# A fused adapter and transformer block: earlier Gelu table loads, a reordered first output projection, and one v projection moved

### Which function is being tuned?

```python
# adapter, its two weights made per batch from h_lang
down = relu(einsum('bld,bnd->bln', x, Wd + dWd[b]) + bd)
x = x + einsum('bln,bdn->bld', down, Wu + dWu[b]) + bu
# block, g1 b1 g2 b2 a1 a2 made per batch
h = layernorm(x) * g1 + b1
q, k, v = split(h @ W_qkv.T + b_qkv)          # 16 heads of 16
o = softmax(q @ k.T / 4) @ v
x = x + (o @ W_o.T + b_o) * a1
h = layernorm(x) * g2 + b2                      # 256 -> 1024 -> 256
x = x + (gelu_tanh(h @ W_f1.T + b_f1) @ W_f2.T + b_f2) * a2
```

### What does the change do?

Three orders are changed. In periods 1 to 7 ScalarE's Gelu table is loaded ahead of the last copy of head outputs instead of behind it. The output projection of batch 0 uses the order that the one of batch 7 had: all products with the high part of oT, then, after a wait for the low part, those with the low part. Both halves of batch 7's v are projected ahead of period 1; in place of the second half behind the first scores stand four filler matmuls, and ScalarE copies that v after the second exponential of the period instead of the fourth.

```diff
@@ ScalarE, inside the loop over heads n and behind it
-                    if i == 1 and n == 3:
+                    if i == 1 and n == 1:
                         copy_v(B - 1, ACC)
+                if i >= 1:
+                    table(ACT.Gelu_apprx_tanh)
                 copy_o(i, 1)
                 c = i - 1
                 if i == 0:
...
                 else:
-                    table(ACT.Gelu_apprx_tanh)
                     if i + 1 < B:
                         copy_negmax(i + 1)
@@ TensorE
             def project_o(i):
                 pe.wait_ge(oT_hi, i + 1)
                 pe.wait_ge(oT_lo, i + 1)
-                if i == 0:
-                    pe.wait_ge(w_lo, 1)
...
-            def project_o_last():
-                i = B - 1
+            def project_o_high_first(i):
                 pe.wait_ge(oT_hi, i + 1)
+                if i == 0:
+                    pe.wait_ge(w_lo, 1)
                 for t in range(TT):
                     for k in range(KT):
                         for w in range(2):
...
                     if i == 1 and n == 0:
-                        project_v(B - 1, ACC, (1,))
+                        keep_busy(M_BANKS[2], 4)
...
                     project_k(B - 1, M_BANKS[1])
-                    project_o(0)
+                    project_o_high_first(0)
                     pe.wait_ge(q_lo, B)
-                    project_v(B - 1, ACC, (0,))
+                    project_v(B - 1, ACC)
                     continue
...
                 else:
-                    project_o_last()
+                    project_o_high_first(i)
                     mlp_in(a, 3, 1)
```

### Where does the old version spend its time?

How to read it: one execution, slowest core, us unless ns; L and a number is a source line. 1 busy time by engine, 2 the same in 40 slices (tenths; PEclk the granted TensorE clock), 3 DMA queues, 4 the chain that set the end, 5 groups by cost and what they waited for, 6 DMA issues and landing times.

```text
span 322.8 us, 6672 instructions
## 1 busy us (share of the span) xinstructions
PE 300.2 (93%) x2644; PEld 236.1 (73%) x2644; DVE 205.2 (64%) x420; ACT 204.0 (63%) x410; POOL 109.5 (34%) x100
## 2 busy tenths in 40 slices
PE   0599789999999899999999999999999999999995
PEld 0132228978889668769779878978978968978995
DVE  0022217766998876786985986885795796631852
ACT  0322104567676883769769778877876966986570
POOL 5000625565353460670251232233143134053220
PEclk9979999999999999999999999999999999999999
DMA  7999999958965325423025025014204302001010
GB/s 282 422 423 421 419 398 399 412 220 280 362 246 197 133 84 177 201 81 119 2 71 193 0 67 175 26 57 134 75 18 151 97 2 67 2 3 66 2 35 33
DMA packets 17743, 52.89 MB, mean 164 GB/s; under 512 B 2080, under 2 KB 4768, under 8 KB 14256
## 3 DMA queue, kind: packets, MB, share of 16 engines
q1 hardware_dynamic: 17712, 52.46, 44.5%
HBM read 41.82 MB, written 10.50 MB: 162 GB/s over the span
## 4 chain that ended last, share of the span: by engine, by line
PE 79%; DMA 11%; DVE 3%; ACT 3%; issue 2%; SPq 1%; POOL 1%; DVEq 0%; POOLq 0%; ACTq 0%
PE PS L1015 41%; PE PS L1231 9%; PE PS L1211 7%; DMA ring<-wdelta_in 6%; PE PS L1180 6%; PE PS L1379 3%; DMA wqkv_f<-wqkv_in 3%; PE PS L1048 3%; PE PS L1270 2%; DMA base<-base_in 2%; PE PS L1041 1%; PE PS L1030 1%; PE PS L1195 1%; DVE negmax L833 1%; PE PS L1189 1%
## 5 line engine op out<-in xcount | busy, mean ns | idle before, releaser
L833 DVE TENSOR_REDUCE negmax<-PS 128x2 f32<-128x512 f32 x128 | 81.9, 686 | 13.1 <-PE PS L1180 12.5
L690 ACT ACTIVATE probs<-PS 128x512 f32<-128x512 f32 x128 | 68.6, 601 | 28.0 <-PE PS L1211 27.9
L398 POOL TENSOR_TENSOR rs<-ve,neghalf 128x2 f32<-128x2 f32 x16 | 13.8, 863 | 89.5 <-DVE ve L758 87.7
L1015 PE MATMUL PS<-wf_hi,g_hi 128*128 128x256 f32 x128 | 38.2, 299 | 0.3 <-DVE g_lo L744 0.3
L1015 PE MATMUL PS<-h2T_hi,wf_hi 128*128 128x256 f32 x124 | 37.7, 304 | 0.0
L1379 PE MATMUL PS<-ring,hbd 128*32 128x512 f32 x128 | 26.5, 698 | 11.1 <-DMA base<-base_in 10.2
L1015 PE MATMUL PS<-wf_lo,g_hi 128*128 128x256 f32 x128 | 36.2, 283 | 0.0
L1015 PE MATMUL PS<-wf_hi,g_lo 128*128 128x256 f32 x128 | 36.1, 282 | 0.0
L1015 PE MATMUL PS<-h2T_lo,wf_hi 128*128 128x256 f32 x124 | 35.0, 282 | 0.0
L1015 PE MATMUL PS<-h2T_hi,wf_lo 128*128 128x256 f32 x124 | 35.0, 282 | 0.0
L1231 PE MATMUL PS<-probs,v_all 128*32 128x256 f32 x512 | 33.0, 384 | 0.0
(11 more groups left out here) (148 smaller groups left out, 677.0 us busy)
## 6 DMA issues: line engine op xcount, KB each, us to landing
ring<-wdelta_in SPq DMA_DIRECT2D x15, 1024.0 KB, 17.5
qk_scr<-qk_parts SPq DMA_DIRECT2D x7, 1024.0 KB, 6.2
q_stack<-qk_scr SPq DMA_DIRECT2D x24, 256.0 KB, 3.2
k_stack<-qk_scr SPq DMA_DIRECT2D x24, 256.0 KB, 3.5
wf_f<-wf_in SPq DMA_DIRECT2D x2, 1024.0 KB, 12.9
a<-a_scr SPq DMA_DIRECT2D x8, 256.0 KB, 3.3
out<-X SPq DMA_DIRECT2D x7, 256.0 KB, 2.6
ring<-wdelta_in SPq DMA_DIRECT2D x2, 512.0 KB, 20.0
```

Source lines behind the costliest of these rows:

```text
L398: pool.tensor_tensor(rs[:, :], ve[:, :], neghalf[:, :], ALU.pow).then_inc(rs_ready, 1)
L690: act.activation(probs[s % 2][:, j].rearrange("p t q -> p (t q)"), bank(s_bank(i, n)), ACT.Exp, scale=DH ** -0.5).then_inc(exp_done, 1)
L833: dve.tensor_reduce(negmax[:, :, r * NE * G + e * G + g], bank2(banks[n % len(banks)] if banks else max_bank(b, n)), AX.X, ALU.max, negate ...
L1015: m = pe.matmul(out_, lhs[a], rhs[c], start=first and i == 0 and a == c == 0, stop=last and i == n - 1 and a == 1, **kw)
```

### How fast was the old version?

| what | value |
|---|---|
| time, median of 3 | 324.48 us |
| profiled execution, its own time | 324.58 us |
| its span | 322.8 us |
| TensorE busy | 300.2 us (93%) |
| VectorE busy | 205.2 us (64%) |
| ScalarE busy | 204.0 us (63%) |
| granted TensorE clock, mean | 0.995 |
| longest wait of TensorE after the start-up (score matmuls for an exponential) | 0.5 us |

### Did it help?

The kernel needs nearly the same time, 0.17% more.

The changed kernel takes 325.03 us, the median of 20 runs (324.75 to 325.83); the kernel before, timed beside it, takes 324.51 us. The ratio is 1.0017 with a 95% interval from 1.0011 to 1.0023, so it is slower by about 0.5 us. That is less than the 0.2% which the prediction took as its bound, but clear of the noise, and it goes the other way than the forecast.

The account below looks back on a forecast made before the run. The prediction took TensorE to bound the kernel from first score to last output. It summed 324.5 - 0.4 + 0.5 = 324.6 us, lowered this to 324.4 us for some absorbed stall, and gave a range from 323.5 to 325.2.

Parts of the forecast that it names:

- the 0.2% which the prediction took as its bound: Whole kernel: chance 0.27 of faster by over 0.2%, 0.55 of within 0.2%, 0.18 of slower.
- The kernel is bound by TensorE, and only its gaps and its work count.: Whole kernel: TensorE is busy for 300.2 of 322.8 us with short waits, so only changed gaps or work count.
- The load does not fit by 0.1 us in five periods, 0.5 us in all.: End of five like periods: load and dummy overrun ScalarE's 1.28 us idle, delaying copy and transposes 0.1 us each.
- Some of this stall is absorbed.: Over the five periods: some of the 0.5 us stall should vanish, taking the sum from 324.6 to 324.4 us.
- An earlier table brings the Gelus little.: Gelus behind the early load: little given back, as the copy of the maxima ahead waits for TensorE; no size given.
- High parts first ends the first output projection 0.45 us earlier.: Boundary of batches 0 and 1: eight high-part matmuls fill the wait for oT's low part; projection ends 0.45 us earlier.
- The scores of period 1 come 0.15 us earlier, and four fillers for six matmuls save 0.3, which makes 0.4 us at the boundary.: Boundary of batches 0 and 1: earlier scores and fewer matmuls gain 0.4 of the 0.75 us the gaps offer.
- The whole of v ahead of the scores leaves them 0.15 of the 0.45 us.: Boundary, under the 0.70 us multiply: whole v projection replaces half, so scores come perhaps 0.15 us earlier, not 0.45.
- The strongest way to the other side: Five periods and boundary: full stalls of 0.15 us or more, ScalarE eats boundary gain, 325.2 us; slower had chance 0.18.

### Why the prediction went the wrong way

**The main cause of the slowdown is the Gelu table load ahead of the copy of head outputs.** It needs 1.28 us, and its dummy activation delays the copy by another 0.1 us. In the five periods 2 to 6 ScalarE was idle for only 1.28 us before that copy. The copy starts 0.13 us late there, and TensorE's transposes of the copied data, which already started right behind it, start late as well: the first batch of eight takes 1.03 us on the chain of waits instead of 0.90. With this edit alone the kernel took 325.12 us against 324.64; with everything but this edit it took 324.47. With the early load only in periods 1 and 7, where the idle was 1.6 us, no transpose was late, and with a second dummy activation behind the load each of periods 2 to 6 grew by another 0.10 us.

Point by point:

- *The kernel is bound by TensorE, and only its gaps and its work count.* This held.
- *The load does not fit by 0.1 us in five periods, 0.5 us in all.* The mechanism and the periods were right. The term measured 0.13 us each, 0.60 to 0.63 us in all.
- *Some of this stall is absorbed.* This step failed. Nothing was absorbed. After each late transpose TensorE has no wait left in which to make it good: four periods grew by 0.51 us, which is four times 0.13. The prediction gave no reason for the absorption and took its own sum of 324.6 us down to 324.4 by it, and with that from slower to faster.
- *An earlier table brings the Gelus little.* Right: in period 1 the engine then idled 1.82 us before the copy of the maxima, which stands ahead of the Gelus and waits for TensorE. In period 7 no such copy stands there. With the early load in periods 1 and 7 alone those Gelus started 1.7 us earlier by the two traces (294.31 against 296.03), and the stretch from the end of the boundary to the end of the chain still took 186.00 us against 185.99.
- *High parts first ends the first output projection 0.45 us earlier.* Too small. From the end of k's projection to the end of the output projection it takes 1.44 us instead of 2.13 (1.68 us for twelve matmuls behind a wait became 0.96 + 0.48 without one), so 0.69 us are gained. As the only edit it made the kernel 0.67 us faster, 323.97 us against 324.64.
- *The scores of period 1 come 0.15 us earlier, and four fillers for six matmuls save 0.3, which makes 0.4 us at the boundary.* This step failed too. The scores came 0.10 us earlier. Fillers for matmuls saved 0.22 with the copy of v at its old place and only 0.03 with the early copy, so 0.13 us were left. The copy of v after the second exponential cost the 0.19 between, since the third pair of scores waits for the third exponential: with the table load and this copy put back, the stretch from k's projection to the end of the boundary took 10.47 us, with the table load alone put back 10.66, and in the kernel before 10.79. The prediction had named that copy but put no price on it.
- *The whole of v ahead of the scores leaves them 0.15 of the 0.45 us.* The direction was right; 0.10 of 0.69 us were left. With high parts first as the only edit the same stretch took 10.10 us, so the whole v in front of the scores, with what the fillers give back, cost the 0.37 us up to 10.47: twelve matmuls (1.45 us) do not fit beneath a multiply of 0.70 us, whereas the six of the half do.
- *The strongest way to the other side: the stalls come in full and ScalarE eats the gain at the boundary, 325.2 us.* In the main this is what happened, at 325.03 us: the stalls came in full at 0.13 us, and ScalarE took 0.19 us of the gain.

Of the sum, 0.4 gained and 0.5 lost became 0.13 gained and 0.60 lost: +0.47 us by the trace, +0.52 measured, where about -0.1 had been forecast. The time stayed within the range, and that is partly luck, as the range was wide beside effects of this size; the sign was wrong. Of the error of 0.57 us by the trace, 0.27 is the gain at the boundary, 0.20 the stall that was not absorbed and 0.10 the size of the stall. Without either of the first two errors alone the forecast would have been a slower kernel (324.6 or 324.7 us).

In the changed kernel the load takes 1.28 us. It starts 0.02 us after the exponentials' end, the dummy 0.01 us after the load's end, and the copy of head outputs 0.11 us after the start of the dummy, which lasts 0.20. The Trainium skill, page "ScalarE: Activation LUTs", section "What ACT_TABLE_LOAD costs", gives about 1283 ns for a load, with a drain of about 1380 ns on top. The trace agrees with the first figure and shows no such drain; here the measurement decides. The same section of the Trainium skill gives an overlap of about 93 ns between activations back to back. The trace about agrees: dummy and copy overlap by 0.20 - 0.11 = 0.09 us.

### What carries over to other kernels?

Before moving an instruction into an engine's idle time, compare the whole length of what moves (here 1.28 us of load and 0.1 us of dummy) with that idle in every period, and look at who waits for what stands behind it: if the bound engine starts 0.05 us after it, an overrun of 0.13 us is paid each time. Work moved into the shadow of a wait pays only as far as the shadow reaches: six matmuls under a 0.70 us multiply were free, twelve were not. A change of several edits should be timed edit by edit; here the best of them alone was 0.67 us faster, and the rest took that back and more.

### What was not expected of the hardware?

- A wait in the middle of TensorE's stream costs more than its own length: behind 0.45 us of waiting twelve matmuls took 1.68 us on the chain, without it 1.44. The first of them is shown as 0.36 us and has none before it to overlap with, where one in the stream adds 0.12 us: that difference is the 0.24 us. The same appears in score pairs, at 0.50 us behind a wait and 0.43 in the stream.
- A further one-column activation lasts 0.19 us, but delays what follows by only 0.09 to 0.11 us.
- The start-up, which no edit touches, varies by more than some of the effects here: k's projection began between 123.69 and 123.90 us in seven of the profiled runs and at 124.45 in one. Stretches measured from a mark inside the trace agreed within some hundredths: the boundary took 10.78 to 10.80 us in the four kernels that have the old one, and 10.66 in both that have the changed one.
